# Biases of later layers: added in a second set of rows and in the relation layer's products

**Profiler page.** One profiled execution on the slowest core, in us unless ns is written; L12 is line 12 of the kernel. 1 busy time (PEld: TensorE's weight loads), 2 busy tenths in 40 slices (PEclk: granted clock), 3 DMA queues, 4 the chain that ended last, 5 costly groups with the idle time before them and its releaser, 6 DMA issues. The chain is left out here.

```text
span 1689.2 us, 17933 instructions
## 1 busy us (share of the span) xinstructions
PE 1265.2 (75%) x4950; PEld 862.3 (51%) x4950; DVE 946.6 (56%) x2573; ACT 560.3 (33%) x1109; POOL 972.9 (58%) x742
## 2 busy tenths in 40 slices
PE   5994992999979999999993676734657656626564
PEld 3763771666656666666662565532223322326453
DVE  6866874344454444444434787733665665734686
ACT  2431431333323333333331233313444444226410
POOL 7308655878047852888826876428856543246176
PEclk8996996999989999999995888876877877757765
DMA  8975324355434467666623444323323332222133
GB/s 269 265 214 124 64 33 108 102 151 151 137 99 140 136 147 160 200 184 188 186 90 100 124 119 113 102 72 91 108 74 86 99 86 60 68 58 69 41 111 90
DMA packets 153638, 203.53 MB, mean 120 GB/s; under 512 B 70598, under 2 KB 108175, under 8 KB 153574
## 3 DMA queue, kind: packets, MB, share of 16 engines
q1 hardware_dynamic: 70932, 136.44, 26.1%
q0 software_dynamic: 80128, 60.07, 16.7%
q10 hardware_dynamic: 2514, 6.30, 1.1%
HBM read 107.04 MB, written 98.25 MB: 122 GB/s over the span
## 5 line engine op out<-in xcount | busy, mean ns | idle before, releaser
L1246 PE MATMUL nn_p_o<-nn_w,nn_hid 128*128 128x256 f32 x1248 | 281.5, 384 | 10.9 <-ACT nn_hid L1179 10.9
L1228 PE MATMUL nn_p_h<-nn_h_t,nn_w 128*128 128x512 f32 (+1 forms) x640 | 278.9, 589 | 0.9 <-DVE nn_h_t L1140 0.9
L1246 PEld LDWEIGHTS nn_p_o<-nn_w,nn_hid 128*128 128x128 f32 x1248 | 235.6, 191 | 49.4 <-issue 18.0
L1228 PEld LDWEIGHTS nn_p_h<-nn_h_t,nn_w 128*128 128x128 f32 x640 | 121.6, 192 | 135.4 <-issue 133.1
L348 POOL DMA_INDIRECT rec_by_node<-rc_rec,rc_rank x80 | 99.5, 1244 | 92.0 <-DVE rc_rank L341 59.4
L1331 POOL DMA_INDIRECT rl_x<-agg,so_peer x80 | 105.9, 1323 | 56.5 <-issue 56.5
L1648 POOL DMA_INDIRECT out_x<-al_spare,so_put x60 | 75.4, 1257 | 107.9 <-issue 64.6
L1155 DVE TENSOR_TENSOR nn_x<-nn_x,nn_p_o 128x512 f32<-128x512 f32 x80 | 54.9, 688 | 146.3 <-PE nn_p_o L1246 141.3
L643 POOL DMA_INDIRECT agg<-em_rows,em_put_idx x40 | 85.2, 2129 | 89.3 <-issue 81.5
L155 ACT ACTIVATE nn_std<-nn_mean_var,eps_col 128x4 f32<-128x4 f32 x40 | 11.9, 297 | 359.3 <-DVE nn_mean_var L150 359.3
L277 POOL DMA_INDIRECT rc_got<-node_table,rc_idx x80 | 109.9, 1374 | 27.0 <-issue 26.0
(11 more groups left out here) (292 smaller groups left out, 2577.1 us busy)
## 6 DMA issues: line engine op xcount, KB each, us to landing
agg<-nn_x SPq DMA_DIRECT2D x5, 4000.0 KB, 52.5
nn_x<-in_x SPq DMA_DIRECT2D x39, 512.0 KB, 5.3
nn_agg<-agg SPq DMA_DIRECT2D x39, 512.0 KB, 7.0
agg<-nn_x SPq DMA_DIRECT2D x39, 512.0 KB
out_x<-nn_x SPq DMA_DIRECT2D x39, 512.0 KB
x_by_record<-so_x_own SPq DMA_DIRECT2D x20, 500.0 KB
al_spare<-x_by_record SPq DMA_DIRECT2D x20, 375.0 KB
em_ef_t<-in_edge_attr_t ACTq DMA_DIRECT2D x10, 500.0 KB, 9.8
```

Source lines behind the costliest of these rows:

```text
L1228: mm = pe.matmul(p_h[k][:, 0:n], w1[:, c, k * P:(k + 1) * P], h_t[:, b, c, 0:n], start=(c == 0), stop=(c == DC - 1))
L1246: mm = pe.matmul(p_o[c][:, jj, :], hid[:, b, k, j * P:(j + 1) * P], w2[:, k, :], start=(k == 0), stop=(k == HC - 1))
```

**Starting point.**

| what | value |
|---|---|
| time, median of 3 runs (range) | 1696.23 us (1691.13 to 1702.02) |
| profiled execution: time / span | 1691.14 us / 1689.2 us |
| mean granted clock of TensorE, of full speed | 0.852 |
| busy share: PE, VectorE, ScalarE, GpSimd | 75%, 56%, 33%, 58% |
| node network, additions of products to x | 305.0 to 893 us |
| relation layer, first fetch to last addition | 897.6 to 1121 us |

**Computes.**

```python
h = jnp.maximum(_layernorm(x, axis=-1), 0.0)
x = x + _L0_gnn_ref(h, edge_attr_256, src, dst, ...)   # _mlp2((1.0 + eps[0]) * h + out_h, Wn1, bn1, Wn2, bn2)
h = jnp.maximum(_layernorm(x, axis=-1), 0.0)
x = x + _L1_gnn_ref(h, edge_index, edge_type_11, weight, bias, alpha)
# _L1_gnn_ref
w = alpha[rel, 0]
support = x @ weight
out = jax.ops.segment_sum(w[:, None] * support[col], row, num_segments=x.shape[0])
out = out + jax.ops.segment_sum(w[:, None] * support[row], col, num_segments=x.shape[0])
return out + bias
```

**Change tried.** The node network no longer puts the later two biases in the rows that it computes and stores in `agg0`. VectorE adds the sum of the two to a copy of each group (`final`), one group later, and SyncE stores this copy in the output. The relation layer's fetched rows then need no subtraction. Its own rows need the biases at the end: the sum of the two is split into three BF16 parts, on partitions 0, 32 and 64 of a tile that is zero elsewhere, and a product with a tile of ones adds it in PSUM ahead of each tile's products.

The order in the relation layer changes too: the statistics are taken three groups ahead, the turning is done two groups ahead and behind the products of the group, the mask's product is a function of its own (`spread`), and the weighing stands between the two additions. The mask `K["same"]` is allocated after the node network. Left out below are declarations and the waits' initial counts.

```diff
@@ -442,10 +442,8 @@
     def scales(self, dve):
         dve.wait_ge(self.small_in, 16 * 4)
         dve.tensor_scalar(self.gain[:, :], self.gain[:, :], 1.0, None, ALU.add).then_inc(self.late_ready, 1)
-        for k in range(2):
-            dve.wait_ge(self.late_ready, k + 1)
-            dve.tensor_tensor(self.shift[:, :], self.shift[:, :], self.late[:, k, :], ALU.add) \
-               .then_inc(self.late_ready, 1)
+        dve.tensor_tensor(self.late[:, 0, :], self.late[:, 0, :], self.late[:, 1, :], ALU.add) \
+           .then_inc(self.late_ready, 1)
         for k in range(self.AHEAD):
             dve.wait_ge(self.x_in[k], 16)
             self.norm.statistics(dve, k, k, self.x[:, k, :, :])
...
+            def store_final(t):
+                sp.wait_ge(final_ready, t.g + 3)
+                sp.dma_start(in_dram(out, t), on_chip(final, t.slot(2), t)).then_inc(final_out[t.slot(2)], 16)
 
             def body(t):
                 b = t.slot(2)
@@ -1067,11 +1073,11 @@
                 sp.dma_start(in_dram(agg0, t), on_chip(x1, b, t)).then_inc(x1_out[b], 16)
                 if t.ahead(XB).exists():
                     load(t.ahead(XB))
-                sp.dma_start(in_dram(out, t), on_chip(x1, b, t)).then_inc(x1_out[b], 16)
                 if isinstance(t.g, int) and t.g == 0:
                     return
                 before = t.ahead(-1)
-                sp.wait_ge(x1_out[before.slot(2)], before.round(2) * 32 + 32)
+                store_final(before)
+                sp.wait_ge(x1_out[before.slot(2)], before.round(2) * 16 + 16)
                 sp.sem_inc(stored, 1)
...
             for b in range(2):
-                sp.wait_ge(x1_out[b], 32 * (NG // 2 + 1))
+                sp.wait_ge(x1_out[b], 16 * (NG // 2 + 1))
             sp.sem_inc(stored, 1)
+            store_final(Step(NG // UN - 1, UN - 1, UN, NG))
+            for b in range(2):
+                sp.wait_ge(final_out[b], 16 * (NG // 2 + 1))
...
+            def finish(t):
+
+                b = t.slot(2)
+                dve.wait_ge(x1_ready, t.g * 2 + 4)
+                dve.wait_ge(final_out[b], t.round(2) * 16)
+                dve.tensor_tensor(final[:, b, :, :], x1[:, b, :, :],
+                                  F.late[:, 0, :].unsqueeze(1).to_broadcast([P, G, D]), ALU.add) \
+                   .then_inc(final_ready, 1)
...
+                if not (isinstance(t.g, int) and t.g == 0):
+                    finish(t.ahead(-1))
                 dve.wait_ge(x_shifted, t.g + 1)
-                dve.wait_ge(x1_out[b], t.round(2) * 32)
+                dve.wait_ge(x1_out[b], t.round(2) * 16)
+                dve.wait_ge(final_ready, t.g + 1)
                 for c in range(2):
                     dve.wait_ge(o_mm, t.g * 2 + c + 1)
                     dve.tensor_tensor(x1[:, b, 2 * c:2 * c + 2, :], x[:, t.r, 2 * c:2 * c + 2, :], p_o[c][:, :, :],
                                       ALU.add).then_inc(x1_ready, 1)
 
-            dve.wait_ge(F.late_ready, 3)
+            dve.wait_ge(F.late_ready, 2)
             for t in start[0:F.AHEAD]:
                 mix(t)
                 if t.g == 0:
                     first_half(t)
-            with dve.Fori(0, PLACES // UN) as i:
+            dve.sem_inc(final_ready, 2)
+            for t in start:
+                body(t)
+            with dve.Fori(1, PLACES // UN) as i:
                 for r in range(UN):
                     body(Step(i, r, UN, NG))
...
+            finish(Step(NG // UN - 1, UN - 1, UN, NG))
...
@@ -1355,11 +1383,7 @@
 
                 b = t.slot(RB)
                 dve.wait_ge(x_in[b], 16 * G * t.round(RB))
-                dve.tensor_tensor(x[:, b, :, :], x[:, b, :, :], late_sum[:, :].unsqueeze(1).to_broadcast([TE, G, D]),
-                                  ALU.subtract).then_inc(x_ready, 1)
-                dve.wait_ge(x_ready, t.g + 1)
                 norm.statistics(dve, t.g, t.slot(2), x[:, b, :, :])
-                norm.scales(dve, t.g, t.slot(2))
 
             def weigh(t):
...
@@ -1369,23 +1393,41 @@
                                             None, ALU.mult)
                 ins.then_inc(weighted, 1)
 
-            def add_own(t):
-                if t.g == NG - C.LATER:
+            def add_own(t, c):
+                if t.g == NG - C.LATER and c == 0:
                     dve.wait_ge(C.own_in, 16 * C.NT)
-                for c in range(2):
-                    i = t.g * G + 2 * c
-                    dve.wait_ge(o_mm, t.g * 2 + c + 1)
-                    dve.tensor_tensor(C.x_own[:, i:i + 2, :], C.x_own[:, i:i + 2, :], p_o[c][:, :, :], ALU.add) \
-                       .then_inc(rows_ready, 1)
+                i = t.g * G + 2 * c
+                dve.wait_ge(o_mm, t.g * 2 + c + 1)
+                dve.tensor_tensor(C.x_own[:, i:i + 2, :], C.x_own[:, i:i + 2, :], p_o[c][:, :, :], ALU.add) \
+                   .then_inc(rows_ready, 1)
+
+            def split_late():
+
+
+                dve.memset(ones_b[:, :], 1.0)
+                dve.memset(late_parts[:, :], 0.0).then_inc(late_ready, 1)
+                dve.wait_ge(late_in, 32)
+                dve.tensor_tensor(late_sum[:, :], late[:, 0, :], late[:, 1, :], ALU.add).then_inc(late_ready, 1)
+                dve.wait_ge(late_ready, 2)
+                left = late_sum[:, :]
+                for k in range(3):
+                    dve.tensor_copy(late_cut[:, k, :], left).then_inc(late_ready, 1)
+                    dve.wait_ge(late_ready, 3 + 2 * k)
+                    at = 32 * k
+                    if k < 2:
+                        dve.tensor_tensor(late_rest[:, k, :], left, late_cut[:, k, :], ALU.subtract)
+                        left = late_rest[:, k, :]
+                    dve.tensor_copy(late_parts[at:at + 1, :], late_cut[at:at + 1, k, :]).then_inc(late_ready, 1)
+                    dve.wait_ge(late_ready, 4 + 2 * k)
 
             dve.memset(run[:, 1, :, GE - 1], 0.0).then_inc(run_ready, 2)
             dve.tensor_copy(ident_b[:, :], K["ident"][0:TE, 0:TE]).then_inc(flag_ready, 1)
-            dve.wait_ge(late_in, 32)
-            dve.tensor_tensor(late_sum[:, :], late[:, 0, :], late[:, 1, :], ALU.add).then_inc(late_ready, 1)
-            dve.wait_ge(late_ready, 1)
+            split_late()
             for t in steps[0:2]:
                 statistics(t)
+                norm.scales(dve, t.g, t.slot(2))
                 weigh(t)
+            statistics(steps[2])
             dve.wait_ge(rec_d_in, 16)
             dve.tensor_copy(flag_d[:, :], V["rec"][:, :, D_SAME]).then_inc(flag_ready, 1)
             dve.tensor_copy(V["at_src"][:, :], V["rec"][:, :, D_AT_SRC])
@@ -1399,15 +1441,20 @@
                     dve.tensor_tensor_scan(run[:, b, c, :], same[:, b, :], p_t[b][c][:, 0:GE],
                                            run[:, 1 - b, c, GE - 1:GE], ALU.mult, ALU.add).then_inc(run_ready, 1)
                 if t.ahead(2).exists():
-                    statistics(t.ahead(2))
-                add_own(t)
+                    norm.scales(dve, t.ahead(2).g, b)
+                if t.ahead(3).exists():
+                    statistics(t.ahead(3))
+                add_own(t, 0)
                 if t.ahead(2).exists():
                     weigh(t.ahead(2))
+                add_own(t, 1)
 
         @block.scalar
         def _(act):
-            def prepare(t):
+            def root(t):
                 norm.root(act, t.g, t.slot(2))
+
+            def rows(t):
                 if t.g >= 2:
                     act.wait_ge(turned, t.g - 1)
...
@@ -1418,23 +1465,24 @@
                     act.wait_ge(run_ready, (t.g - 2) * 2 + 4)
                 act.copy(same[:, t.slot(2), :], p_s[:, 0:GE]).then_inc(same_ready, 1)
 
-            prepare(steps[0])
-            mask(steps[0])
-            prepare(steps[1])
+            for t in steps[0:2]:
+                root(t)
+                rows(t)
+                mask(t)
+            root(steps[2])
             for t in steps:
-                if t.ahead(1).exists():
-                    mask(t.ahead(1))
                 if t.ahead(2).exists():
-                    prepare(t.ahead(2))
+                    mask(t.ahead(2))
+                    rows(t.ahead(2))
+                if t.ahead(3).exists():
+                    root(t.ahead(3))
                 act.wait_ge(same_d_mm, t.g + 1)
                 at = t.g * TD * TE
                 act.copy(K["same"][:, at:at + TD * TE], p_d[:, 0:TD * TE]).then_inc(same_d_ready, 1)
 
         @block.tensor
         def _(pe):
-            def turn(t):
-
-                b = t.slot(2)
+            def spread(t):
                 if t.g >= 1:
                     pe.wait_ge(same_ready, t.g)
...
@@ -1442,6 +1490,9 @@
                     mm = pe.matmul(p_s[:, j * TE:(j + 1) * TE], C.rec[:, i, C_SAME:C_SAME + 1].to_broadcast([TE, P]),
                                    K["ident"][0:TE, 0:TE], start=True, stop=True)
                 mm.then_inc(same_mm, 1)
+
+            def turn(t):
+                b = t.slot(2)
```

(31 more changed lines are left out.)

**Estimate beforehand.** Three competing loops, the largest 8.3 us (scans, products, add) and 8.1 us (GpSimd's DMAs), gave 8.4 us a relation-layer group, saving 31 us; less about 2 us at the node network's end, about 28 us saved: 1668 us, range 1655 to 1686.

**After the run.** The edit saved 0.64% of the run time.

| | before | after |
|---|---|---|
| median of 12 runs (range) | 1697.11 us (1691.13 to 1708.45) | 1688.8 us (1674.52 to 1695.94) |
| ratio to before, 95% interval | | 0.9936 [0.9907, 0.9965] |
| profiled execution: span, mean clock | 1689.2 us, 0.852 | 1683.9 us, 0.854 |
| scans, first to last start, and per step (of 19) | 922.8 to 1115.4 us, 10.14 us | 921.2 to 1102.7 us, 9.55 us |
| relation layer, its first fetch to the next layer's first fetch | 897.6 to 1132.4: 234.8 us | 896.7 to 1120.1: 223.4 us |

The kernel is faster by 0.6%, about 8 us, where 28 were forecast. The relation layer gave 11.4 us in the profiled executions.

A forecast was written before the change was run, and what follows sets the result against it.

The forecast's parts named there:

- the list of loops that compete for the pace: Relation layer: three loops compete, VectorE 6.7 us, scans with products and last add 7.5 to 8.3, GpSimd's DMAs 8.1.
- the 8.4 us a group: Relation layer: expected time a group after the change, 1.7 us less for 18 groups, 31 us.
- scan, products and addition: Relation layer: two scans, products and last add take 7.5 us at full clock, 8.3 us with products stretched by 0.84.
- GpSimd's row: Relation layer: GpSimd issues four fetches and one store a group, (1.32 + 0.30) x 5 = 8.1 us.
- The subtraction and ScalarE's waits: Relation layer: the subtraction, 1.20 us a group, goes, and VectorE's waits for ScalarE are hidden.
- VectorE's term: Relation layer: VectorE's work a group without the subtraction, 7.93 - 1.20 = 6.7 us.
- The added products: Relation layer: four BF16 products a group replace the subtraction, reckoned at 0.6 us from 0.28 for two of half the columns.
- The clock: Relation layer: products stretched by the granted 0.84; a clock near one half, products 7.4 us, would eat nearly all the gain.
- The node network: Bound by PE, busy 572.95 of 585 us, so the second set's add of about 1.2 us a group hides there.
- The 2 us forecast for its end: End of the node network: one add and one store come later, about 2 us.

**Why the prediction was wrong.**

The prediction was 1668 us, range 1655 to 1686; the kernel took 1688.8 us. The direction was right and the gain, 28 us forecast and 8 measured, was not.

**The main cause.** The change takes the statistics three groups ahead, but leaves the fetches of their rows where they were in GpSimd's order: behind a store that has to wait for the group's last addition, and, for the fifth group, behind eight gathers that are needed only at the end. The statistics then waited 41.3 us for rows, where this wait had been 3.2 us. With each group's store one step later and the eight gathers last, and nothing else changed, this wait was 10.2 us and the kernel took 1652.17 us, 36.6 us under the kernel after (ratio to before 0.9734, interval 0.971 to 0.9758).

**The step that failed** is the list of loops that compete for the pace in the relation layer, and with it the 8.4 us a group that was taken from it; 9.55 were measured, and the layer gave 11.4 us where 31 were forecast. The list had VectorE's work (6.7 us), scan, products and addition (7.5 to 8.3 us), and the time in which GpSimd issues five DMAs (8.1 us). All three were sized about right: with both edits to the order of GpSimd's DMAs the step was 7.74 us. Missing was the loop that goes through all of them: last addition, store, four fetches, landing, statistics of the next step. In the kernel after, the last fetch goes out 7.4 us after the scan starts, its rows land 4.2 us later at the median, and they are asked for 2.6 us into the next step. A step under 7.4 + 4.2 - 2.6 = 9.0 us is therefore followed by a wait. With steps of 7.2 us where nothing waits for rows, this alone makes 8.1 us a step (an estimate), no more than GpSimd's row had. Two things lifted it to 9.55: the one wait of 11.8 us behind the eight gathers, and last fetches that landed 6.2 to 8.2 us after their issue in five of the sixteen groups from the fifth on. The late landings stood beside SyncE's store of finished rows, into which this order puts the fetches; whether the store delays them was not tested by itself. So the order of GpSimd's DMAs is shown as the cause by the runs that moved them, and its division into late issue and late landing is read from the traces.

The trace of before could have told. A group's last fetch there, and the subtractions of the group ahead of it and of the group itself, which were the first to use the rows:

```profile
975.47 1.27 POOL L1331 DMA_INDIRECT rl_x<-agg,so_peer  x1 [0.30 <-issue]
...
978.03 1.19 DVE L1358 TENSOR_TENSOR rl_x<-rl_x,rl_late_sum 125x1024 f32<-125x1024 f32 x1
...
987.96 1.19 DVE L1358 TENSOR_TENSOR rl_x<-rl_x,rl_late_sum 125x1024 f32<-125x1024 f32 x1
```

These rows landed 6.7 us after their fetch, at 982.1: 5.8 us ahead of their use at 987.96, but 4.1 us behind the place one step earlier, at 978.03, to which the change moved that use. Of the eleven groups from the sixth on whose landing this trace tells, five landed too late for a use one step earlier, by 2.8 to 6.7 us. GpSimd's row was read as a rate, while what counted was when the last fetch leaves and how soon its rows are needed.

**The subtraction and ScalarE's waits.** Forecast to go, 1.20 us a group and the waits between statistics and weighing: they did (21.6 us of subtraction and 16.8 us of waits for ScalarE gone). With the statistics put back to two groups ahead, the waits for ScalarE returned (31.8 us), those for rows fell to 8.0, and the step stayed at 9.55 us. So this part of the order gained nothing while the rows came late. What it is worth with the DMAs moved was not measured by itself. A small slip in VectorE's term changed nothing: 7.93 us is its work in 10 us, and in a step of 10.14 us it is 8.0, which leaves 6.8 us and not 6.7 without the subtraction.

**The added products.** Forecast at 0.6 us a group. In the kernel after, in a group at full clock, the block of products runs from 959.21 to 963.33 us, 4.1 us against 3.72 before: 0.4 us. The 0.6 was near by luck: it was taken from 0.28 us for two products of half the columns, and scaled by number and by columns that gives 1.1. They don't limit: the fastest kernel has them all.

**The clock.** The step was reckoned with the 0.84 granted before. Stretches of 20 us in the stage after had 0.74 to 1.00, and with both edits 0.91 to 1.00. It wasn't what took the gain: the waits for rows were ended by DMAs, and moving DMAs alone took them from 41.3 to 10.2 us.

**The node network.** Forecast: the added copies, 1.2 us a group, hide behind TensorE. They did, with 41 us more of VectorE's work in 585 us and TensorE's busy time at 572.31 us against 572.95. The 2 us forecast for its end can't be seen: the next layer's first fetch came 0.9 us earlier, and it came anywhere from 890.9 to 901.7 us in five kernels with the same code up to it.

**Scatter.** The relation layer got 11.4 us shorter in the profiled executions, and the kernel 8.3 us by its median. The 8.3 contain scatter from elsewhere: the layers behind the relation layer, with unchanged code, took 556.8 to 564.8 us in six profiled executions.

**What to carry to other kernels.**

When a consumer is moved a step earlier, its producer's queue has to be followed too: find where the load stands in the issuing engine's order, what that engine waits for ahead of it, and add up issue, landing and the time until the first use. A queue that keeps up by its rate can still be late on many steps. Where one engine issues everything, loads that aren't needed soon go behind the urgent ones, and a store that waits for this step's result is best issued a step later, so that no load stands behind its wait.

**What was not expected of the hardware.**

Rows gathered by GpSimd landed 4.2 us after their issue at the median, but in the kernel after some took up to 8.2 us. Those over 6 us were always the last of four fetches, and always with SyncE's 500 KB store started within 0.7 us of it. That isn't the whole rule. With only GpSimd's stores one step later, last fetches took up to 8.6 us, and that one had SyncE's nearest store 4.3 us away. With both edits, fetches issued back to back and 133 GB/s moved in the stage (921 to 1090 us), the median was 4.7 us and the longest 6.7. What delays single landings was not tried.
